# Expert stages: the normalisation's scaling on ScalarE, in a pipeline spread over more rounds

**Profiler page.** The page is one execution under the profiler, slowest core; times in us unless marked ns, Lnnn a source line. Parts: engine busy times, 40 slices in busy tenths (PEclk is TensorE's granted clock), DMA queues, the critical chain, the costliest instruction groups (busy, mean ns, idle before and its releaser), DMA issues. The chain is left out here.

```text
span 4297.8 us, 56963 instructions
## 1 busy us (share of the span) xinstructions
PE 3045.0 (71%) x13196; PEld 2093.2 (49%) x13196; DVE 3008.8 (70%) x6431; ACT 2161.1 (50%) x4259; POOL 2929.9 (68%) x3305
## 2 busy tenths in 40 slices
PE   2279888988888888432804999989998998212880
PEld 1134444444444444222701787777777787202770
DVE  4459988888888888782621788778778787712662
ACT  1145555555555555212501778778777787102550
POOL 2149988988898899645515878878878875365450
PEclk6579999999999999656955999999999999556995
DMA  9233444443343444433631000000000000422663
GB/s 152 78 94 100 116 103 103 107 104 92 97 115 98 106 105 103 130 124 113 218 103 40 1 12 5 8 13 5 8 11 7 9 8 1 140 71 87 222 213 89
DMA packets 277568, 355.80 MB, mean 83 GB/s; under 512 B 28051, under 2 KB 248084, under 8 KB 267300
## 3 DMA queue, kind: packets, MB, share of 16 engines
q1 hardware_dynamic: 218596, 278.18, 24.3%
q10 hardware_dynamic: 41216, 52.89, 3.7%
q0 software_dynamic: 17472, 21.66, 1.7%
HBM read 269.71 MB, written 82.86 MB: 82 GB/s over the span
## 5 line engine op out<-in xcount | busy, mean ns | idle before, releaser
L808 POOL TENSOR_TENSOR mb_dbu<-mb_du,mb_bb 128x375 f32<-128x375 f32 x1024 | 943.6, 942 | 133.0 <-DVE mb_du L847 68.3
L759 ACT ACTIVATE mb_da<-mb_dt,mb_a_neg 128x375 f32<-128x375 f32 x1024 | 559.3, 569 | 340.8 <-DVE mb_hs L894 296.7
L2097 POOL TENSOR_TENSOR at_pr<-at_pr,at_gs 125x750 f32<-125x750 f32 x384 | 551.9, 1437 | 30.1
L649 PE MATMUL mb_py<-mb_hcd,mb_ident 128*128 128x375 f32 x1152 | 525.2, 543 | 34.6 <-DVE mb_hcd L886 34.5
L894 DVE TENSOR_TENSOR_SCAN mb_hs<-mb_da,mb_hs,mb_dbu 128x375 f32<-128x375 f32 x512 | 488.3, 985 | 11.7 <-ACT mb_da L759 6.2
L894 DVE TENSOR_TENSOR_SCAN mb_hs<-mb_da,mb_dbu 128x375 f32<-128x375 f32 x512 | 455.4, 924 | 58.1 <-ACT mb_da L759 26.9
L794 POOL TENSOR_TENSOR mb_hcp<-mb_hs,mb_cc 128x375 f32<-128x375 f32 x448 | 425.3, 949 | 72.4 <-DVE mb_hs L894 67.3
L2016 DVE TENSOR_REDUCE at_mx<-at_sc 125x1 f32<-125x750 f32 x384 | 357.9, 932 | 154.2 <-PE at_sc L1802 153.5
L2008 DVE TENSOR_TENSOR at_plo<-at_pt,at_phi 125x375 fp32r<-125x375 f32 x768 | 384.1, 541 | 70.7 <-ACT at_phi L1903 64.6
L886 DVE TENSOR_TENSOR mb_hcd<-mb_hs,mb_cb 128x375 f32<-128x375 f32 x576 | 302.3, 527 | 116.4 <-PE mb_cb L632 116.1
L1814 PE MATMUL at_pt<-at_ident,at_pr 125*125 125x125 f32 x2304 | 354.4, 289 | 28.7 <-DVE at_plo L2008 14.4
(11 more groups left out here) (240 smaller groups left out, 6391.9 us busy)
## 6 DMA issues: line engine op xcount, KB each, us to landing
mb_bb<-brow SPq DMA_DIRECT2D x128, 750.0 KB, 5.6
f_wb<-wsc SPq DMA_DIRECT2D x62, 1028.0 KB, 5.3
mb_cc<-brow SPq DMA_DIRECT2D x224, 187.5 KB, 3.2
wsc<-f_ws ACTq DMA_DIRECT2D x16, 1024.0 KB, 5.6
f_xg<-xs SPq DMA_DIRECT2D x62, 193.5 KB, 5.5
f_wf<-in_f_W ACTq DMA_DIRECT2D x32, 256.0 KB, 5.7
xs<-tok_empty SPq DMA_DIRECT2D x1, 7546.5 KB, 77.9
mb_xs<-xln SPq DMA_DIRECT2D x16, 375.0 KB, 5.6
```

The costliest lines, as they stand in the source:

```text
L649: nc.tensor.matmul(py[:, c, 0:H], ident[:], (hcp if by_pool(n) else hcd)[:, x % 4], start=False, stop=(at_j % (UNITS // 2) >= UNITS // 2 - ...
L759: nc.scalar.activation(da[:, j % DA, 0:H], dt[:, d, c, k * H:(k + 1) * H], ACT.Exp, scale=a_neg[:, d, c, n:n + 1]).then_inc(da_ready, 1)
L808: nc.gpsimd.tensor_tensor(dbu[:, j % 4], du[:, d, c, k * H:(k + 1) * H], bb[:, g % 4, n % BN], ALU.mult).then_inc(dbu_ready, 1)
L2097: nc.gpsimd.tensor_tensor(pr[:, u % 3], pr[:, u % 3], gs[:, c:c + 1].to_broadcast([T, L]), ALU.mult).then_inc(scaled, 1)
```

**Starting point.**

| what | value |
|---|---|
| median of 3 runs | 4305.88 us |
| profiled execution, time / span | 4299.53 us / 4297.8 us |
| VectorE, GpSimd, ScalarE, TensorE busy | 3008.8, 2929.9, 2161.1, 3045.0 us |
| f0: VectorE's first sum to the first slot ready (L1452 to L1544) | 1781.26 to 1927.60 us |
| f1: first scattered row (L1421) | 3788.55 us |
| f0, one round on VectorE: sum of directions, statistics, residual add, statistics | 0.94, 2.0, 0.96, 2.0 us |
| f0, the same round: first scaling, second scaling, choose | 1.62, 6.79, 1.8 us |
| f0, the same round on GpSimd: two powers, gamma, beta, rest of the weights | 1.98 and 1.37, 1.89, 1.80, 2.34 us |
| f1, one round on VectorE: the add, each scaling | 2.98, 1.62 us |
| f1, the weight round of ScalarE: DMA issues | 0.35, 0.45, 0.96 to 1.03 us |

**Reference program.**

```python
# end of the Mamba block, then the expert layer f0
out = (f + b) * 0.5
out = (out - mu) * jax.lax.rsqrt(var + 1e-05) * ln_g + ln_b
h = h + jax.nn.silu(out) + x                     # x = layernorm(h)
...
h = h + _L0_ffn_ref(_layernorm(h, axis=-1), ...) # route, gelu(xt @ w1 + b1) @ w2 + b2
...
# the expert layer f1: a layer norm inside as well as outside
h = h + _L1_ffn_ref(_layernorm(h, axis=-1), ...)
    h = (x - mu) * jax.lax.rsqrt(var + LN_EPS) * ln_g + ln_b
    topk_vals, topk_idx = jax.lax.top_k(jnp.einsum('btd,ed->bte', h, w_r) + b_r, K)
```

**Change tried.** The scaling goes from VectorE (`ln_apply`, subtract and multiply) to ScalarE (`scaled_by_act`, scale and bias per partition), in both norms and both stages. GpSimd computes the bias that this needs, -mean x rstd, in two more operations of 125x6 behind each power. The calls get new rounds: f0's second norm, turn and choice come later (S2 = 3, TURN = 4, choice at 5, before 2, 2 and 3), f1's choice at 3 instead of 2. The residual add of f1 moves into `second_stats`.

```diff
+def scaled_by_act(nc, out, x, rstd, shift):
+    for k in range(NT):
+        ins = nc.scalar.activation(out[:, k], x[:, k], ACT.Identity, scale=rstd[:, k:k + 1], bias=shift[:, k:k + 1])
+    return ins
+
+def scale_and_shift(nc, rstd, shift, var_eps, mv, consts, step):
+    step(nc.gpsimd.tensor_tensor(rstd, var_eps, consts[:, 0], ALU.pow))
+    step(nc.gpsimd.tensor_tensor(shift, rstd, consts[:, 1], ALU.mult))
+    return nc.gpsimd.tensor_tensor(shift, shift, mv[:, :, 0], ALU.mult)
...
+    S1, S2, TURN, CHOOSE = (1, 3, 4, 6) if O else (0, 1, 2, 4)
+    LAST = B + CHOOSE
...
 (TensorE)
-            for it in range(B + O + 1):
+            for it in range(LAST):
                 if O and it < B:
                     turn_sums(it)
-                if 0 <= it - O - 1 < B:
-                    turn_back(it - O - 1)
-                    logits(it - O - 1)
+                if 0 <= it - TURN < B:
+                    turn_back(it - TURN)
+                    logits(it - TURN)
 (ScalarE)
-            for it in range(B + O + 1):
+            def first_apply(b):
+                act.wait_ge(rstd1_ready, b + 1)
+                if b >= 3:
+                    act.wait_ge(res_ready, b - 2)
+                    if not O:
+                        act.wait_ge(var2_ready, b - 2)
+                x = turned[:, b % 2] if O else res[:, b % HS]
+                scaled_by_act(nc, gl[:, b % 3], x, rstd[:, b % 2, 0], shift[:, b % 2, 0]).then_inc(g_scaled, 1)
+
+            def second_apply(b):
+                act.wait_ge(rstd2_ready, b + 1)
+                x = res[:, b % HS] if O else gl[:, b % 3]
+                scaled_by_act(nc, xn[:, b, :, 0:D], x, rstd[:, b % 2, 1], shift[:, b % 2, 1]).then_inc(xn_ready, 1)
+
+            for it in range(LAST):
+                if O and 0 <= it - 2 < B:
+                    silu(it - 2)
                 if O and it < B:
                     read_sums(it)
+                if 0 <= it - TURN < B:
+                    read_back(it - TURN)
+                if 0 <= it - S1 < B:
+                    first_apply(it - S1)
+                if 0 <= it - S2 < B:
+                    if res_s is not None:
+                        act.wait_ge(res_ready, it - S2 + 1)
+                        act.dma_start(tiles(res_s[it - S2]), res[:, (it - S2) % HS]).then_inc(h_stored[(it - S2) % HS], 16)
+                    second_apply(it - S2)
                 if 1 <= it <= E:
                     store_w(it - 1)
                 if it < E:
                     split_hi(it)
...
 (GpSimd)
-            for it in range(B + O + 1):
-                if 0 <= it - O < B:
-                    root(var1_ready, rstd1_ready, it - O, 0)
-                if 0 <= it - O - 1 < B:
-                    root(var2_ready, rstd2_ready, it - O - 1, 1)
-                if O and 0 <= it - 1 < B:
-                    gamma_beta(it - 1)
+            for it in range(LAST):
+                if 0 <= it - S1 < B:
+                    roots(var1_ready, rstd1_ready, it - S1, 0)
+                if 0 <= it - S2 < B:
+                    roots(var2_ready, rstd2_ready, it - S2, 1)
+                if O and 0 <= it - S1 < B:
+                    gamma_beta(it - S1)
                 if it < E:
                     pool.wait_ge(whi_ready, it + 1)
                     nc.gpsimd.tensor_tensor(ws[:, it % 2, :, 1], wf[:, it % 2], ws[:, it % 2, :, 0], ALU.subtract).then_inc(wlo_ready, 1)
 (VectorE)
-            for it in range(B + O + 2):
+            for it in range(LAST):
                 if O and it < B:
                     add_directions(it)
-                if 0 <= it - O < B:
-                    first_stats(it - O)
-                if 0 <= it - O - 1 < B:
-                    second_stats(it - O - 1)
-                if 0 <= it - O < B:
-                    first_apply(it - O)
-                if 0 <= it - O - 1 < B:
-                    second_apply(it - O - 1)
-                if 0 <= it - O - 2 < B:
-                    choose(it - O - 2)
+                if 0 <= it - S1 < B:
+                    first_stats(it - S1)
+                if 0 <= it - S2 < B:
+                    second_stats(it - S2)
+                if 0 <= it - CHOOSE + 1 < B:
+                    choose(it - CHOOSE + 1)
```

More of the change, by code:

```diff
@@ L1022, in stage_moe @@
         restart = m.sb("restart", [T, E, K])
-        mhalf, spare = m.sb("mhalf", [T, NT]), m.sb("spare", [T, 1])
+        consts, spare = m.sb("consts", [T, 2, NT]), m.sb("spare", [T, 1])
         gamma, beta = m.sb("gamma", [T, D]), m.sb("beta", [T, D])
@@ L1031, in stage_moe @@
         stats, mv = m.sb("stats", [T, 2, 2, NT, 6]), m.sb("mv", [T, 2, 2, NT, 2])
-        var_eps, rstd = m.sb("var_eps", [T, 2, 2, NT]), m.sb("rstd", [T, 2, 2, NT])
+        var_eps, rstd, shift = (m.sb(n, [T, 2, 2, NT]) for n in ("var_eps", "rstd", "shift"))
         xn = m.sb("xn", [T, B, NT, RW])
@@ L1065, in stage_moe @@
         var2_ready, rstd2_ready, xn_ready = m.sem("var2_ready"), m.sem("rstd2_ready"), m.sem("xn_ready")
-        xn_turned, xT_ready, gb_step = m.sem("xn_turned"), m.sem("xT_ready"), m.sem("gb_step")
+        xn_turned, xT_ready, gb_step, pool_step = m.sem("xn_turned"), m.sem("xT_ready"), m.sem("gb_step"), m.sem("pool_step")
         h_stored = [m.sem(f"h_stored{s}") for s in range(HS)]
@@ L1277, in read_sums @@
                 if b >= 2:
+                    act.wait_ge(var1_ready, b - 1)
                     act.wait_ge(g_scaled, b - 1)
@@ L1386, in _, with roots @@
                 name_rows(0, b)
-            def root(var_ready, rstd_ready, b, r):
+            step = chain(pool, pool_step, 0)
+            def roots(var_ready, rstd_ready, b, r):
                 pool.wait_ge(var_ready, b + 1)
-                nc.gpsimd.tensor_tensor(rstd[:, b % 2, r], var_eps[:, b % 2, r], mhalf[:], ALU.pow).then_inc(rstd_ready, 1)
+                scale_and_shift(nc, rstd[:, b % 2, r], shift[:, b % 2, r], var_eps[:, b % 2, r], mv[:, b % 2, r], consts,
+                                step).then_inc(rstd_ready, 1)
             def gamma_beta(b):
@@ L1397, in gamma_beta @@
                 nc.gpsimd.tensor_tensor(at, at, beta[:].unsqueeze(1).to_broadcast([T, NT, D]), ALU.add).then_inc(g_ready, 1)
-            pool.wait_ge(dve_consts, 4)
+            pool.wait_ge(dve_consts, 5)
             pool.wait_ge(s_loaded, 16 * N_S)
-            for it in range(B + O + 1):
-                if 0 <= it - O < B:
-                    root(var1_ready, rstd1_ready, it - O, 0)
-                if 0 <= it - O - 1 < B:
-                    root(var2_ready, rstd2_ready, it - O - 1, 1)
-                if O and 0 <= it - 1 < B:
-                    gamma_beta(it - 1)
+            for it in range(LAST):
[5 more added lines that the diff above has]
+                    gamma_beta(it - S1)
                 if it < E:
@@ L1438, in _ @@
             nc.vector.memset(slot[:], 0).then_inc(dve_consts, 1)
-            nc.vector.memset(mhalf[:], -0.5).then_inc(dve_consts, 1)
+            nc.vector.memset(consts[:, 0], -0.5).then_inc(dve_consts, 1)
+            nc.vector.memset(consts[:, 1], -1.0).then_inc(dve_consts, 1)
             dve.wait_ge(iota_made, 2)
@@ L1443, in _ @@
             dve.wait_ge(iota_made, 4)
-            dve.wait_ge(dve_consts, 4)
+            dve.wait_ge(dve_consts, 5)
             dve.wait_ge(s_loaded, 16 * N_S)
@@ L1458, in first_stats @@
                     dve.wait_ge(h_loaded[b % HS], 16 * (b // HS) + 16)
+                if b >= 2:
+                    dve.wait_ge(g_scaled, b - 1)
                 x = turned[:, b % 2] if O else res[:, b % HS]
                 ln_stats(nc, x, stats[:, b % 2, 0], mv[:, b % 2, 0], var_eps[:, b % 2, 0], step, spare[:]).then_inc(var1_ready, 1)
[L1462 to L1468, removed]
             def second_stats(b):
@@ L1473, in second_stats @@
                     dve.wait_ge(h_loaded[b % HS], 16 * (b // HS) + 16)
-                    nc.vector.tensor_tensor(res[:, b % HS], res[:, b % HS], gl[:, b % 3], ALU.add).then_inc(res_ready, 1)
+                else:
+                    dve.wait_ge(g_scaled, b + 1)
+                if b >= 2:
+                    dve.wait_ge(xn_ready, b - 1)
+                nc.vector.tensor_tensor(res[:, b % HS], res[:, b % HS], gl[:, b % 3], ALU.add).then_inc(res_ready, 1)
+                if O:
                     dve.wait_ge(res_ready, b + 1)
@@ L1477, in second_stats @@
                 ln_stats(nc, x, stats[:, b % 2, 1], mv[:, b % 2, 1], var_eps[:, b % 2, 1], step, spare[:]).then_inc(var2_ready, 1)
[L1479 to L1482, removed]
             def choose(b):
```

**After the run.** New time over old: 0.9939, so faster.

The changed kernel takes 4282.05 us (median of 7 runs, 4271.42 to 4286.53) against 4307.06 us for the kernel before on the same chip (7 runs). The ratio is 0.9939, with a 95% interval of 0.9921 to 0.9957: faster by some 25 us.

A forecast was written before the change was run, and what follows sets the result against it. With VectorE relieved, a GpSimd-ScalarE loop was to bound the rounds: f0's rounds win 19 us, its end loses 2, f1's end wins perhaps 4, in all about 21 us. Forecast 4285 us, between 4265 and 4301.

The forecast's parts named there:

- VectorE is the bound, end to end: In both stretches VectorE sets the round, busy end to end: 15.69 us in f0, 11.65 us in f1.
- The second scaling of f0 is long because GpSimd's operations run beside it: On VectorE in f0, the second scaling takes 6.79 us, against 1.62 for the first, because GpSimd's operations run beside it.
- f1's new loop is as long as the old round, 11.6 us: GpSimd-ScalarE loop in f1: 11.1 us, with hand-offs some 11.6, equal to the old round, so next to nothing won.
- The scaling costs 1.7 us on ScalarE: In the new GpSimd-ScalarE loop, ScalarE's scaling of the second norm was put at 1.7 us.
- f0's round falls to 12.5 us: f0's round: gamma and beta fit beside ScalarE's 4.8 us, VectorE's two adds still push against GpSimd; 12.5 us expected.
- Six full rounds of f0 win 3.2 us each, 19 us, and the longer pipeline costs 2 us at its end: In f0, six full rounds win about 3.2 us each, 19 us; the longer pipeline costs some 2 us at the end.
- The longer pipeline wins 4 us at the end of f1: At the end of f1, the change wins perhaps 4 us.
- The products might cost as much as the power: Rival: GpSimd's small products cost nearly a power; f1's loop grows 2.5 us, f0 wins only 10, kernel about 4316 us.

**Why the prediction was right, and where its steps were not.**

The forecast of 4285 us (4265 to 4301) held: 4282.05 us, and a gain of 25 us for the forecast 21 us. The main cause is as forecast. VectorE set the rounds of both stages, and taking the two scalings off it shortens them: f1's round from 11.65 to 9.96 us, f0's four long rounds from 15.7 us to between 11.8 and 15.6 us. With the scaling moved alone and the order of the rounds left as it was, the kernel took 4282.04 us, ratio 0.9935, and the two stretches were 20.2 us shorter; with the whole change they are 24.3 us shorter. How the forecast gain was spread over the parts was wrong, and that the parts added up is in part luck.

- **VectorE is the bound, end to end.** Right. With the rounds spread and the scaling left on VectorE, f1's round stayed at 11.55 us (11.65 before); with the scaling on ScalarE it was 9.95 us, whether or not the rounds were spread. In f0 VectorE was the bound too, but the spread with the scaling left on VectorE won 8.2 us there, so moving the scaling was not the only way to a shorter round.
- **The second scaling of f0 is long because GpSimd's operations run beside it.** Right: six operations that take 1.62 us with GpSimd idle took 6.79 us beside GpSimd's product with gamma, its sum with beta and its remainder (the low halves of the weights), and 4.73 us where the remainder came later; on ScalarE the same six took 2.40 us beside gamma and beta. The Trainium skill, "SBUF — State Buffer", section "SBUF: two separate sides", says that VectorE (in a mode that uses two ports, or with two inputs in SBUF) and GpSimd share a port pair by an exclusive lock, held for a whole instruction, and that ScalarE never waits for it. These numbers agree; f0's first scaling, which also took 1.62 us while GpSimd's power of 1.37 us ran beside it (from 1849.39 and 1849.56 us in the kernel before), shows no such lock.
- **f1's new loop is as long as the old round, 11.6 us.** Wrong: 9.96 us. The sum put both powers, one scaling of 1.7 us and 2.0 us of transfer issues one behind the other. The trace has one power on the chain (the second runs beside the first scaling), both scalings (2.4 us each, 4.72 us in all), and no issue: the sequencer issues the transfers while scalings are still queued. The errors partly cancel: 2.0 us too much for the power, 2.0 us for the issues, 0.5 us for hand-offs, and 3.0 us too little for the scalings. That this loop is the bound was right: with the weights' rounding put ahead of the scalings the round fell to 8.29 us and f1 by another 12.1 us. So f1 won 8.9 us, not the forecast 4 us, and won most of it in the rounds (8.4 us from the first remainder to the last), where the forecast had next to nothing.
- **The scaling costs 1.7 us on ScalarE.** Mis-sized: 2.40 us for six, 0.48 us each, 0.385 us apart. The Trainium skill, "ScalarE: Activation LUTs", section "What ACT_TABLE_LOAD costs", gives for an activation 186 ns and 0.833 ns an element, 93 ns more for each per-partition operand, and an overlap of 93 ns between neighbours. For 128 elements with scale and bias this makes 479 ns each and 386 ns apart, an estimate from that page; the trace agrees. It would have put the scalings right.
- **f0's round falls to 12.5 us.** Too good: 13.0, 13.5, 15.6 and 11.8 us. Two waits of f0 were not in the sum. The weights' store is now issued right behind the batch's store, and its issue takes up to 5.25 us. The longer pipeline holds each of four residual buffers a round longer, so the load for the next batch, and the Mamba block's results behind it in the same queue, go out later. Eight buffers, which take away the second wait, won 0.7 us; the batch's store put behind the weights' store, which takes away most of the first, lost 6.4 us; with both, the rounds took 10.9 to 12.3 us and f0 136.1 us.
- **Six full rounds of f0 win 3.2 us each, 19 us, and the longer pipeline costs 2 us at its end.** Wrong in both parts. Only four rounds took 15.7 us in the kernel before; the earlier ones took 10.6 to 14.4 us from remainder to remainder. From the first sum of the two directions on VectorE, with which a batch enters, to the last f0 takes 14.0 us less than before, not 19 us, and the end, from the last sum to the slots of the tokens, became shorter, not longer: 50.9 us after 52.5 us. With 0.3 us lost ahead of the first sum that makes the 15.4 us of the forecast 17 us. That it comes so near is luck.
- **The longer pipeline wins 4 us at the end of f1.** About right by itself: from the last remainder to the slots f1 takes 25.8 us (30.6 before). But the start of the pipeline gives it back: the first remainder starts 20.3 us into the stage (16.0 before).
- **The products might cost as much as the power.** They did not: 0.20 us each, beside 1.32 us for the power.

The total was closer than its parts, since f1 was 4.9 us better and f0 1.6 us worse than forecast.

**What to carry to other kernels.**

When work moves off the engine that sets the pace, draw the new loop as each engine's sequencer sees it: what its queue lets run side by side (transfer issues behind queued arithmetic) is not a term of the sum as long as it is the shorter of the two, as in f1 here and not in f0, and what is scaled in small pieces is paid for piece by piece (here 0.385 us for 128 elements a partition). A pipeline spread over more rounds holds its buffers longer; count the buffers and look at what stands behind the waiting load in the same queue. Two waits that hide each other must be taken away together before either can be judged.

**What the runs showed of the hardware that was not expected.**

ScalarE's sequencer went on to a transfer's issue while seven scalings ahead of it had not started (3696.71 us in the changed kernel's f1). The Trainium skill, "Advanced Engine Details and Errata", section "Engine Queue Depths", gives a queue of 8 for ScalarE; the seven seen agree with that.

The issue of one store of 1 MB took between 0.35 and 6.64 us. In f0's rounds of the kernel before, where the batch's store came behind it, it took 0.35 to 0.37 us; with the batch's store ahead of it in the same queue it took 1.08 to 5.25 us in five rounds of the changed kernel (0.35 us in the last). There the three longest (3.03 to 5.25 us) came within 1.5 us of the end of the issue of a load of the Mamba block's results, the two of 1.08 and 1.22 us more than 10 us after one. Neither is the whole cause: with the spread rounds and the scaling on VectorE, the batch's store just ahead and the last such load more than 10 us ago, it took 5.12 us; with eight buffers and the batch's store behind, it took 2.28 and 2.22 us in two rounds. How much each adds was not separated.

Raising six values on each of 125 partitions to a power took GpSimd 1.32 us, a product of the same shape 0.20 us.
